# Turning queries and keys on TensorE in place of transposing DMAs, with a new order of stages

### What does this kernel compute?

```python
# x: (8, 256, 256); 32 query heads and 8 key/value heads of 8 elements; layernorm without gain
def attn(x, Wq, Wk, Wv, Wo, b_out):
    b, T, d = x.shape
    hd = HEAD_DIM
    q = (x @ Wq).reshape(b, T, N_HEADS, hd).transpose(0, 2, 1, 3)
    k = (x @ Wk).reshape(b, T, N_KV_HEADS, hd).transpose(0, 2, 1, 3)
    v = (x @ Wv).reshape(b, T, N_KV_HEADS, hd).transpose(0, 2, 1, 3)
    cos, sin = _rope_tables(T, hd)
    q = _apply_rope(q, cos, sin)
    k = _apply_rope(k, cos, sin)
    qg = q.reshape(b, N_KV_HEADS, N_GROUPS, T, hd)
    scores = jnp.einsum('bkgtd,bksd->bkgts', qg, k) / jnp.sqrt(jnp.asarray(hd, x.dtype))
    scores = jnp.where(causal[None, None, None, :, :], scores, jnp.asarray(-jnp.inf, x.dtype))
    attn = jax.nn.softmax(scores, axis=-1)
    ctx = jnp.einsum('bkgts,bksd->bkgtd', attn, v)
    ctx = ctx.reshape(b, N_HEADS, T, hd).transpose(0, 2, 1, 3).reshape(b, T, d)
    return ctx @ Wo + b_out

def ffn(x, w_router, wg, wu, wd, sg, su, sd):   # 8 experts, top 2 of sigmoid scores, inner size 640
    ...
    gate = jax.nn.silu(jnp.einsum('th,eih->tei', xt, wg))
    up = jnp.einsum('th,eih->tei', xt, wu)
    expert_out = jnp.einsum('tei,ehi->teh', gate * up, wd)
    out = jnp.einsum('te,teh->th', comb, expert_out)
    ...                                          # and two shared experts for every token

x = x + _layernorm(attn(_layernorm(x), Wq, Wk, Wv, Wo, b_out))
x = x + _layernorm(ffn(_layernorm(x), ...))
```

### What does the change do?

Each tile's queries and keys are turned by TensorE: three groups (q0, q1 and k) of eight 128x128 bf16 transposes, each group into one PSUM bank of the ring, and ScalarE copies each bank to QT or KT. The 32 transposing DMAs and their two pairs of semaphores go, and what waited for them waits for the groups or the copies. The tables of offsets, the order inside a step and the shares of steps in the tail are new as well.

```diff
@@ -43,22 +43,22 @@
 SCALE = 8 ** -0.5
 
 FRONT = {"f_stats": -94, "f_dev": -93, "f_qkv": -78, "f_taken": -79, "f_rope": -74, "f_first": -69, "f_second": -67, "f_third":
-         -63, "q": -56, "k": -57}
-FRONT0 = {"f_stats": -102, "f_dev": -93, "f_qkv": -75, "f_taken": -79, "f_rope": -75, "f_first": -69, "f_second": -68,
-          "f_third": -63, "q": -63, "k": -63}
-FRONT1 = {"f_stats": -102, "f_dev": -93, "f_qkv": -78, "f_taken": -79, "f_rope": -79, "f_first": -73, "f_second": -68,
-          "f_third": -65, "q": -57, "k": -56}
-BACK = {"b_turn": 47, "b_turned": 47, "b_out": 53, "b_taken": 53, "b_stats": 54, "b_dev": 55, "b_add": 59, "b_stats2": 61,
-        "b_dev2": 63, "b_norm2": 65, "b_turn2": 70, "b_high": 70, "b_low": 68, "b_route": 75, "b_kept": 75}
-ORDER = "a 2 x b d l s1 s0 m0 s2 w v W V t m1 s3 m2 T m3"
+         -66, "q1": -57, "q1_out": -57, "q0": -54, "q0_out": -56, "k": -50, "k_out": -50}
+FRONT0 = {"f_stats": -102, "f_dev": -93, "f_qkv": -78, "f_taken": -79, "f_rope": -75, "f_first": -69, "f_second": -68,
+          "f_third": -66, "q1": -59, "q1_out": -59, "q0": -56, "q0_out": -58, "k": -51, "k_out": -51}
+FRONT1 = {"f_stats": -102, "f_dev": -93, "f_qkv": -78, "f_taken": -79, "f_rope": -76, "f_first": -69, "f_second": -68,
+          "f_third": -66, "q1": -54, "q1_out": -55, "q0": -52, "q0_out": -54, "k": -47, "k_out": -47}
+BACK = {"b_turn": 46, "b_turned": 44, "b_out": 53, "b_taken": 53, "b_stats": 54, "b_dev": 55, "b_add": 59, "b_stats2": 61,
+        "b_dev2": 62, "b_norm2": 65, "b_turn2": 70, "b_high": 70, "b_low": 71, "b_route": 75, "b_kept": 75}
+ORDER = "a 2 x b d l s1 s0 s2 m0 v W V w t m1 m2 T s3 m3"
 
 
 PICKS = ((0, 14), (14, 2))
-TAILS = (3, 2, 1, 2, 2, 3, 1, 1, 3, 3, 1, 2, 1, 3)
+TAILS = (3, 2, 1, 3, 1, 3, 1, 2, 2, 2, 2, 2, 2, 2)
 RANK, TOKEN, ROWS0 = 11, 18, 19.0
 PICK = {3: [(0, 0)], 4: [(0, 1)], 5: [(0, 2), (0, 3), (0, 4)], 6: [(0, 5), (0, 6)], 7: [(0, 7), (0, 8)], 8: [(0, 9), (1, 0), (1,
         1)], 9: [(1, 2), (1, 3), (1, 4), (1, 5), (1, 6), (1, 7), (1, 8), (1, 9)]}
-CHOOSE = {9: [0, 1, 2], 10: [3, 4, 5, 6], 11: [7, 8], 12: [9, 10, 11, 12], 13: [13, 14], 14: [15], 15: [16, 17, 18], 16: [19],
+CHOOSE = {9: [0, 1, 2], 10: [3, 4], 11: [5, 6, 7, 8], 12: [9, 10, 11, 12], 13: [13, 14, 15], 14: [16, 17], 15: [18], 16: [19],
           17: [20], 18: [21, 22]}
 
 
@@ -242,7 +242,7 @@
     for s in stages:
         if s[0] == "ring":
             ring = list(s[1])
-        elif s[0] in ("mean", "f_qkv", "early", "late", "turn", "back", "b_turn", "b_out", "b_turn2", "b_route"):
+        elif s[0] in ("mean", "f_qkv", "q0", "q1", "k", "early", "late", "turn", "back", "b_turn", "b_out", "b_turn2", "b_route"):
             n = 2 if s[0] == "late" else 1
             b = min((b for b in ring if b + n - 1 in ring), key=lambda b: max(ring.index(b + m) for m in range(n)))
             wide = max(pair.get(b + m, 0) for m in range(n))
@@ -427,7 +427,6 @@
         full = [sem(f"full{b}") for b in range(8)]
         free = [sem(f"free{b}") for b in range(8)]
         d_x = [sem(f"d_x{b}") for b in range(NB)]
-        d_q, d_k = ([sem(f"d_{n}{T}") for T in range(2)] for n in "qk")
         d_nm = [sem(f"d_nm{a}") for a in range(2)]
         d_cf, d_wq, d_rp, d_cb, d_wo, d_bo, d_wr, d_cr, d_out = (
             sem(n) for n in ("d_cf", "d_wq", "d_rp", "d_cb", "d_wo", "d_bo", "d_wr", "d_cr", "d_out"))
@@ -502,11 +501,6 @@
             elif c >= 0:
                 e.wait_ge(h_lo, sum(not narrow(k) for k in range(c + 1)))
 
-        def turned_in(e, i):
-
-            e.wait_ge(d_q[i % 2], 16 * (i // 2 + 1))
-            e.wait_ge(d_k[i % 2], 16 * (i // 2 + 1))
-
         def read(e, key):
 
             if key in use:
@@ -558,7 +552,9 @@
 
             def turned(n):
                 for T in range(2):
-                    turned_in(e, 2 * (n // 8) + T)
+                    read(e, ("q0", 2 * (n // 8) + T))
+                    read(e, ("q1", 2 * (n // 8) + T))
+                    read(e, ("k", 2 * (n // 8) + T))
 
             def early(k):
 
@@ -619,6 +615,16 @@
                         t = mm(o, VZ[:, b % 4, kb, g // 2, 32 * m:32 * m + 32], PF[:, n % 3, at:at + n_q],
                                m + kb == 0, m == 1 and kb == 1)
                 t.then_inc(pv, 1)
+
+            def spread(key, ready, src):
+                i = key[1]
+                e.wait_ge(ready, i + 1)
+                e.wait_ge(d_cb, 16)
+                c = take(key)
+                o = bank(c).bitcast(BF16)
+                for n in range(8):
+                    t = eng.transpose(o[:, 128 * n:128 * n + 128], src(n), ident)
+                t.then_inc(full[c], 1)
 
             def up(c):
                 q, ic, n = CHUNKS[c]
@@ -744,6 +750,11 @@
                     for k in range(2):
                         t = mm(bank(c, 0, 384), XT[:, k, 128 * i:128 * i + 128], WQ[:, k, :], k == 0, k == 1)
                     t.then_inc(full[c], 1)
+                elif what in ("q0", "q1"):
+                    m = int(what[1])
+                    spread(s, q_4, lambda n: QC[:, i % 2, 16 * m + 2 * n:16 * m + 2 * n + 2, :].rearrange("p h d -> p (h d)"))
+                elif what == "k":
+                    spread(s, k_4,lambda n: KC[:, i % 2, n, :, :].rearrange("p u d -> p (u d)"))
                 elif what == "early":
                     early(i)
                 elif what == "late":
@@ -815,7 +826,7 @@
 
             for s in stages:
                 what, i = s[0], s[1]
-                made_by = {"f_taken": "f_qkv", "turned": "turn",
+                made_by = {"f_taken": "f_qkv", "q0_out": "q0", "q1_out": "q1", "k_out": "k", "turned": "turn",
                            "b_turned": "b_turn", "b_taken": "b_out", "b_high": "b_turn2", "b_kept": "b_route", "xt": "xt"}.get(what)
                 if made_by:
                     c, k = use[made_by, i]
@@ -825,6 +836,18 @@
                     e.wait_ge(r_a, i - 1)
                     e.wait_ge(v_1, i - 1)
                     eng.activation(RQ[:, i % 2, :], bank(c, 0, 384), ACT.Copy, scale=RS[:, i:i + 1]).then_inc(free[c], 1)
+                elif what in ("q0_out", "q1_out"):
+                    b, T, m = i // 2, i % 2, int(what[1])
+                    made(e, (what[0:2], i))
+                    e.wait_ge(scored, 16 * (b - 2))
+                    copy(QT[:, b % 3, 8 * m:8 * m + 8, 128 * T:128 * T + 128],
+                         bank(c).bitcast(BF16).rearrange("p (n t) -> p n t", t=128)).then_inc(free[c], 1)
+                elif what == "k_out":
+                    b, T = i // 2, i % 2
+                    kv = bank(c).bitcast(BF16).rearrange("p (n t) -> p n t", t=128)
+                    made(e, ("k", i))
+                    e.wait_ge(scored, 16 * (b - 2))
+                    copy(KT[:, b % 3, :, 128 * T:128 * T + 128], kv).then_inc(free[c], 1)
                 elif what == "turned":
                     made(e, ("turn", i))
                     for a in range(2):
@@ -862,7 +885,9 @@
                     else:
                         e.wait_ge(d_sh[m // 2], 16 if q == 0 else 32)
                     if q == 0:
-                        turned_in(e, 15)
+                        made(e, ("q0", 15))
+                        made(e, ("q1", 15))
+                        made(e, ("k", 15))
                         e.wait_ge(v_1, 16)
                     elif q == 1:
                         e.wait_ge(rt, 21)
@@ -930,12 +955,13 @@
                 eng.tensor_tensor(RR[:, T, :], RA[:, T, :], RB[:, T, :], ALU.add).then_inc(r_r, 1)
                 e.wait_ge(r_r, i + 1)
                 e.wait_ge(zero, 5)
-                e.wait_ge(d_q[T], 16 * (i // 2))
+                made(e, ("q0", i - 2))
+                made(e, ("q1", i - 2))
                 eng.tensor_copy(Q[:, :, 0:3, :], R[:, 0:32, :].unsqueeze(2).broadcast_to([P, 32, 3, 8])).then_inc(q_1, 1)
 
             def second(i):
                 T, r, vb, v, R, Rt, Q, K = parts_of(i)
-                e.wait_ge(d_k[T], 16 * (i // 2))
+                made(e, ("k", i - 2))
                 eng.tensor_copy(K[:, :, :, 1:6:2, :], R[:, 32:40, :].unsqueeze(2).unsqueeze(3).broadcast_to([P, 8, 2, 3, 8])).then_inc(k_1, 1)
                 e.wait_ge(q_1, i + 1)
                 eng.tensor_tensor(Rt[:, 0:32, :], R[:, 0:32, :], Q[:, :, 0, :], ALU.subtract).then_inc(q_2, 1)
@@ -1468,19 +1494,7 @@
             shared(0, 0)
             for s in stages:
                 what, i = s[0], s[1]
-                if what == "q":
-                    b, T = i // 2, i % 2
-                    e.wait_ge(q_4, i + 1)
-                    e.wait_ge(scored, 16 * (b - 2))
-                    eng.dma_start_transpose(QT[:, b % 3, :, 128 * T:128 * T + 128],
-                                            QC[:, T, :, :].rearrange("p h d -> p (h d)")).then_inc(d_q[T], 16)
-                elif what == "k":
-                    b, T = i // 2, i % 2
-                    e.wait_ge(k_4, i + 1)
-                    e.wait_ge(scored, 16 * (b - 2))
```

(4 more changed lines are left out.)

### Where does the old version spend its time?

The page is one execution under the profiler, slowest core; times in us unless marked ns, Lnnn a source line. Parts: engine busy times, 40 slices in busy tenths (PEclk is TensorE's granted clock), DMA queues, the critical chain, the costliest instruction groups (busy, mean ns, idle before and its releaser), DMA issues.

```text
span 698.7 us, 13666 instructions
## 1 busy us (share of the span) xinstructions
PE 639.1 (91%) x5164; PEld 492.1 (70%) x5164; DVE 569.8 (82%) x1222; ACT 373.2 (53%) x653; POOL 303.9 (44%) x441
## 2 busy tenths in 40 slices
PE   4187899999998998999998999999999999899994
PEld 2023344555454554888887999999999999788883
DVE  3699999999999996567878888888888888458885
ACT  1004455565555677444335777877777877422230
POOL 4204344545444557100136454454454440078854
PEclk9568999999999999999999999999999999999997
DMA  9922233532232100000038687678776774032311
GB/s 296 261 48 46 49 63 55 74 69 56 64 70 57 40 18 12 14 17 1 6 129 312 205 268 243 220 262 263 246 263 229 244 250 144 9 91 84 98 54 53
DMA packets 79664, 87.02 MB, mean 125 GB/s; under 512 B 54224, under 2 KB 69072, under 8 KB 79600
## 3 DMA queue, kind: packets, MB, share of 16 engines
q0 software_dynamic: 11872, 54.53, 23.6%
q1 hardware_dynamic: 67312, 30.97, 18.0%
q10 hardware_dynamic: 416, 0.66, 0.3%
HBM read 63.86 MB, written 9.31 MB: 105 GB/s over the span
## 4 chain that ended last, share of the span: by engine, by line
PE 65%; DVE 26%; issue 3%; ACT 2%; POOL 2%; DMA 1%; SPq 1%; another core or an unknown queue 0%; DVEq 0%; POOLq 0%; ACTq 0%
PE PS L529 62%; DVE NM L969 8%; DVE NM L965 4%; DVE QC L934 1%; PE PS L727 1%; PE PS L540 1%; DVE RR L930 1%; ACT WH L814 1%; DVE RA L923 1%; DVE YY L913 1%; DVE X L1259 1%; DVE RT L941 1%; SPq L1475 1%; DVE QC L948 1%; DVE BN L1231 1%
## 5 line engine op out<-in xcount | busy, mean ns | idle before, releaser
L1194 DVE TENSOR_TENSOR HF<-SS,PS 128x256 f32<-128x256 f32 (+2 forms) x141 | 68.7, 487 | 71.3 <-PE PS L529 34.8
L1282 DVE TENSOR_TENSOR WL<-RAW,WH 128x768 fp32r<-128x768 f32 x125 | 118.3, 960 | 5.9 <-ACT WH L814 5.5
L836 ACT ACTIVATE PF<-PS 128x1536 f32<-128x1536 f32 x64 | 92.8, 1450 | 49.5 <-PE PS L529 49.3
L878 ACT ACTIVATE SS<-PS 128x256 f32<-128x256 f32 (+2 forms) x141 | 62.0, 439 | 89.3 <-PE PS L529 79.1
L529 PE MATMUL PS<-WH,HH 128*128 128x256 f32 x355 | 103.1, 291 | 5.7 <-DVE ACC L1204 3.1
L1393 POOL TENSOR_SCALAR_AFFINE_SELECT PF<-PF 128x512 f32<-128x512 f32 x128 | 80.3, 651 | 60.0 <-ACT PF L836 60.0
L814 ACT ACTIVATE WH<-RAW 128x768 fp32r<-128x768 f32 x125 | 103.0, 841 | 0.0
L529 PE MATMUL PS<-WL,HH 128*128 128x256 f32 x355 | 100.3, 282 | 0.0
L529 PE MATMUL PS<-WH,HL 128*128 128x256 f32 x355 | 100.3, 282 | 0.0
L814 ACT ACTIVATE HH<-HF 128x256 fp32r<-128x256 f32 (+1 forms) x120 | 58.1, 484 | 78.3 <-DVE HF L1194 71.8
L529 PE MATMUL PS<-XGH,WH 128*128 128x256 f32 x320 | 90.4, 282 | 0.8
(11 more groups left out here) (193 smaller groups left out, 1439.9 us busy)
## 6 DMA issues: line engine op xcount, KB each, us to landing
ys<-YO SPq DMA_DIRECT2D x16, 256.0 KB
RAW<-in_wsh SPq DMA_DIRECT2D x4, 768.0 KB, 6.7
X<-in_x SPq DMA_DIRECT2D x8, 256.0 KB, 6.5
XT<-in_xt SPq DMA_DIRECT2D x8, 256.0 KB, 6.6
xn<-YY SPq DMA_DIRECT2D x16, 128.0 KB, 1.7
out<-X SPq DMA_DIRECT2D x16, 128.0 KB
ys<-YO SPq DMA_DIRECT2D x7, 128.0 KB
RAW<-in_wsh SPq DMA_DIRECT2D x2, 384.0 KB, 7.5
```

Source lines behind the costliest of these rows:

```text
L836: eng.activation(PF[:, i % 3, :], PS[:, 0:1536], ACT.Exp, scale=SCALE).then_inc(expd, 1)
L878: eng.activation(ss, both(i, bank(b))[0], ACT.Silu).then_inc(free[b] if dense(i) else silu, 1)
L1194: eng.tensor_tensor(hf, ss, both(c, bank(b))[1], ALU.mult).then_inc(free[b], 1)
L1282: eng.tensor_tensor(WL[q % 2][:, c], RAW[raw_of(q)][:, c], WH[q % 2][:, c].bitcast(F32), ALU.subtract).then_inc(w_lo, 1)
```

### What were the times without the change?

| what | value |
| --- | --- |
| median of 3 runs | 703.11 us |
| the profiled execution | 701.22 us, span 698.7 us |
| busy over the span | TensorE 639.1, its weight loader 492.1, VectorE 569.8, ScalarE 373.2, GpSimd 303.9 us |
| 0 to 60 us | TensorE 33.71, VectorE 38.98, ScalarE 7.86 us; granted TensorE clock 0.72 |
| 60 to 200 us | TensorE 130.19, VectorE 138.11, ScalarE 78.26 us |
| 200 to 255 us | TensorE 52.45, VectorE 51.45, ScalarE 33.08 us |
| 255 to 300 us | TensorE 41.30, VectorE 28.05, ScalarE 28.69 us |

### What was predicted before the run?

The prediction took VectorE's row maxima and casts to bound the middle of attention. From 703 us it took 6 to 8 us for the start and added 3 to 8 us for the middle: about 700 us, range 688 to 717.

### Faster or slower?

Slower: a run takes 0.92% more time than it did.

The changed kernel takes 709.42 us (median of 20 runs, 705.54 to 713.86) where the kernel before takes 702.51 us (20 runs, 698.85 to 705.45). The ratio is 1.0092, with a 95% interval of 1.0072 to 1.0112: 6.9 us slower by the medians, clear of noise. The profiled execution took 709.97 us, with a span of 708.1 us.

What follows compares the result with a forecast made beforehand.

Steps and rivals of the forecast that it cites:

- What bounds the middle: Attention, 60 to 200 us: VectorE, busy 138.11 of 140 us, sets the pace; TensorE is about 90% loaded.
- The step that failed: Middle of attention: 19 to 34 us of transposes against 13 us or somewhat more to spare on TensorE; plus 3 to 8 us.
- What was added: TensorE in attention: 384 transposes, eight taking 0.5 to 0.9 us; about 38 of 48 groups between 60 and 200 us.
- The other side: Middle of attention: a group costs 0.9 us, TensorE becomes the bound, excess about 20 us, total 716 us; chance of slower 0.37.
- ScalarE's copies: ScalarE, 60 to 200 us: 48 copies of 128x1024, about 1 us each, 39 us there; 117 of 140 us busy, which fits.
- The start: Before 30 us: first scores some 5 us earlier without the transposing DMAs, VectorE loses idle time; minus 5 to 8 us.
- Order and tails: End of attention: the new order and tails move it by 1 or 2 us, either way.
- The sum: Whole kernel: 703 less 6 to 8, plus 3 to 8, about 700 us, range 688 to 717.

### Why was the prediction wrong?

The kernel was forecast at 700 us, most likely faster; it takes 709.42 us against 702.51. The main cause is TensorE in attention, which runs in 64 steps (one key/value head of one batch, with one exp on ScalarE), 8 to a batch. In 8 middle steps (29.6 us before) the chain of work of the changed kernel consists of TensorE alone, and six groups of eight transposes take 3.4 us of it (two of 0.55 and one of 0.61 us in each half). The rest of TensorE's work in those steps is 31.55 - 3.4 = 28.1 us, 1.5 us less than the same steps took before with VectorE as the bound. So 1.5 us of the transposes fitted into TensorE's slack and 1.9 us came on top: 7.0 us between steps 16 and 48. Another 1.9 us were lost between steps 8 and 16, and those the transposes' matmuls don't explain (see below).

- **What bounds the middle.** The prediction took VectorE as the bound (busy 138 of 140 us from 60 to 200 us) and TensorE as about 90% loaded. VectorE as the bound holds in the trace of before. In the changed kernel VectorE is busy 133 and TensorE 135 of 140 us, and TensorE is the bound.
- **The step that failed** is the overlap in this stage. The prediction counted 13 us of waits of TensorE's weight loader, "or somewhat more", as room for the transposes, and from 19 to 34 us of new work it made "plus 3 to 8 us", since part would fall into waits booked as "issue". Neither was room of that size. What TensorE could take without becoming the bound was 1.5 us in 8 middle steps, about 7 us in 140. In the kernel before it was busy 28.41 of 29.60 us of such steps, and 9.8 of the 140 us idle. The loader's waits booked as "issue" hardly gave way: from 60 to 200 us they are 42.9 us before and 38.9 us after (26.0, 6.4, 4.7 and 1.8), while the chain of the changed kernel's middle steps is TensorE alone. The stage lost 9.5 us from the first to the last exp, 8.9 of them between steps 8 and 48.
- **What was added** was mis-sized as well, to the other side. A group was estimated at 0.5 to 0.9 us, and 0.55 to 0.61 was measured on the chain. But the prediction put 38 of the 48 groups between 60 and 200 us, and only 27, counted by their copies, lie there (14 before, 7 after): six in 8 steps of 30 us. So the new work was 27 times 0.57, 15 us, not 19 to 34. It is luck that 38 groups of 0.57 us less 13 us give 9 us, about what was lost: with the right count the same subtraction gives 2 us. The loss is explained by 15 us of work and 7 us of room.
- **The other side.** The strongest way to a slower kernel was named with this very mechanism, TensorE as the bound of the middle, at 716 us. The mechanism came true; its excess of 20 us did not, as both the cost of a group and their number were lower.
- **That the transposes cause it** was tried by leaving seven of eight away with all copies kept: 8 middle steps shrank from 31.55 to 30.54 us, which is 1.0 of the 1.9 us, and steps 8 to 48 from 155.65 to 151.87 us. VectorE was then busy 29.90 of 30.5 us and on the chain again. The other 0.9 us stay open. They lie between VectorE, busy 0.6 us longer than before, the copies, and the transposes that were left.
- **The tables of offsets and order** are not the cause in the middle: put into the kernel with the DMAs they left it at 29.64 us for 8 steps, and the transposes with the old tables are 8.2 us slower than with the new ones in steps 8 to 48. Between steps 8 and 16 it is otherwise: before 28.02 us, the new tables alone 30.42, the whole change 29.92, with seven of eight transposes left away still 29.83, and the transposes with the old tables 31.36. So the transposes' matmuls don't make those 1.9 us under the new tables, and the tables alone would be enough to; what does make them stays open.
- **ScalarE's copies** were predicted at 1 us each and to fit; they took 1.02 us, and as words of 4 bytes 0.60 us, which shortened 8 middle steps by 0.2 us and steps 8 to 48 by 1.55 us. They fit, but a second copy of each doesn't: made twice, they cost 13.1 us in steps 8 to 48. The Trainium skill ("ScalarE: Activation LUTs", the section on what a table load costs) puts an ACTIVATE with immediate scale and bias at 186 ns and 0.833 ns an element; worked out, that is an estimate of 1.04 us for 1024 elements and 0.61 us for 512, and the traces agree with 1.02 and 0.60 us.
- **The start** was said to bring 5 to 8 us, 6 to 8 in the sum. The first score matmul does start 6.2 us earlier (25.23 against 31.47 us), but the first exp only 4.75 us earlier: TensorE's clock stood at its lower level, 1.2 GHz (granted 0.50), from 29 to 38 us, after TensorE had been busy 4.3 of the 6 us before, and there three groups of the next tile, 1.04 us each, ran between the first score matmuls.
- **Order and tails** were to move the end of attention by 1 or 2 us. Put into the kernel with DMAs, the tables made the last exp 2.7 us later. But they also move the router's work in the experts, which the prediction passed over: it put everything behind attention at nothing. At the handover from the shared to the routed experts the profiled execution lost another 4.6 us.
- **The sum.** All three missed to the same side: the start gave 4.75 us instead of 6 to 8, the middle cost 9.5 instead of 3 to 8, and the handover, not in the sum, cost 4.6 in the profiled execution.

The stretches of 4 us around the longest wait at the handover, before and then after: busy time of TensorE, its weight loader, VectorE, ScalarE and GpSimd, then granted clock, DMA share and GB/s:

```profile
378.00:382.00 4.00, 0.88 (x8) 0.67 (x7) 4.00 (x10) 2.60 (x6) 1.73 (x2) 1.00 0.94 354
382.00:386.00 4.00, 4.00 (x36) 4.00 (x35) 2.88 (x6) 1.98 (x5) 2.08 (x3) 1.00 0.95 351
```

```profile
384.00:388.00 4.00, 0.91 (x8) 0.67 (x6) 3.17 (x7) 3.16 (x6) 0.72 (x2) 0.88 0.93 347
388.00:392.00 4.00, 3.13 (x15) 3.16 (x16) 2.59 (x7) 0.69 (x2) 1.78 (x3) 0.50 0.67 215
392.00:396.00 4.00, 4.00 (x28) 4.00 (x28) 1.69 (x3) 1.78 (x5) 1.69 (x2) 0.77 0.57 179
```

And the end of that wait on TensorE in the changed kernel:

```profile
388.87 0.55 PE L523 MATMUL PS<-WH,HH 128*128 128x256 f32 x1 [3.96 <-DVE ACC L1230]
```

Before, TensorE waited 3.12 us there and kept its full clock, 2.4 GHz. In the changed kernel it waited 3.96 us, after a shorter wait of 0.47 us, was busy only 0.91 us in the 4 us from 384 us on, and came back at half of the clock. With only the router's places put back, the four chunks of the shared experts' first layer at the start of the handover took 16.96 us again instead of 18.19, but the clock still fell, to 0.68, and the median, 709.59 us, was no lower. Each part of the change alone lost time there too. The kernel with DMAs and the new tables took 7.1 us more than before from the last exp to the end and came back at a clock of 0.50, the one with transposes and the old tables 5.6 us more and 0.57. So the loss belongs to no one part of the change, and how the 4.6 us divide between the router's places, the landing of the gathered weights and the clock stays open. By the medians the change costs 6.9 us and by the last exp 4.8, so about 2 us is an estimate of what the handover cost on average.

### What carries over to other kernels?

When work moves from a DMA to an engine, take that engine's room from the steps themselves: the time of the bound less the engine's own time, in the same steps. Here TensorE had 1.5 us left in 29.6, the new work was 3.4, and the difference came back in every 8 middle steps. The waits of its weight loader are not that room, neither those for other engines nor those booked as "issue". Count the pieces of new work by the period in which they repeat (six groups in 30 us make 27 or 28 in 140, not 38); two wrong terms can cancel and hide each other. And doubling a suspected cost shows the next limit, not the present one: halve it or take it away to learn what it costs now.

### What did the runs show of the hardware?

A group of eight 128x128 bf16 transposes, from its first matmul to the next instruction on TensorE at full clock (0.46 and 0.54 us, 58 to 68 ns a transpose):

```profile
179.35 0.62 PE L626 MATMUL PS<-CB,QC 128*128 128x128 bf16 x8
179.81 0.38 PE L523 MATMUL PS<-CB 128*128 128x512 bf16 x1
...
185.68 0.61 PE L626 MATMUL PS<-CB,KC 128*128 128x128 bf16 x8
186.22 0.86 PE L523 MATMUL PS<-PF,VZ 128*32 128x256 f32 x16
```

The Trainium skill ("TensorE: Matmul & The Clock Gate", the section on the back-to-back issue gap) has a sustained spacing of about 81 ns for matmuls of 128 columns with their weight loads; here the measurement, 58 to 68 ns, decides.

The clock at the start was higher too. Before (first two rows), TensorE had nothing to do from 20 to 31.4 us, and its granted clock stood at 0.50 until 44.4 us; the changed kernel (last two) was busy 9.61 us of the first stretch and had 0.80 and 0.71. The clock is the third number from the end.

```profile
20.00:31.40 11.40, 0.00 (x0) 0.00 (x0) 6.76 (x24) 0.58 (x1) 1.77 (x5) 0.50 1.09 260
31.40:44.40 13.00, 12.25 (x49) 3.83 (x49) 10.20 (x19) 0.00 (x0) 0.25 (x1) 0.50 0.34 65
```

```profile
20.00:31.40 11.40, 9.61 (x65) 4.73 (x64) 10.56 (x29) 5.42 (x7) 2.13 (x6) 0.80 0.27 110
31.40:44.40 13.00, 12.31 (x76) 5.70 (x76) 11.22 (x26) 4.20 (x6) 1.03 (x3) 0.71 0.01 2
```

What an instruction of VectorE takes depends on where the order puts it against GpSimd's causal mask. Between steps 24 and 32 two casts of the keys (KC) went from 0.34 to 0.51 us each and two additions (X) from 0.60 to 0.73 us, while two normalizations (YY) went from 0.67 to 0.40 us. In the changed kernel the first four start during the mask and the last two behind or at its end. In sum the durations of VectorE's instructions there grew only from 34.6 to 34.8 us (they overlap). The rest of the 0.6 us by which its busy time grew is less overlap of neighbouring instructions. In the kernel before, YY started during the mask and ended 0.14 us after it; in the changed one, the same instruction started behind the mask:

```profile
113.95 1.22 POOL L1393 TENSOR_SCALAR_AFFINE_SELECT PF<-PF 128x512 f32<-128x512 f32 x2
...
114.64 0.67 DVE L913 TENSOR_SCALAR YY<-X,MV,RS 128x256 f32<-128x256 f32 x1
```

```profile
126.29 1.23 POOL L1419 TENSOR_SCALAR_AFFINE_SELECT PF<-PF 128x512 f32<-128x512 f32 x2
...
127.71 0.40 DVE L938 TENSOR_SCALAR YY<-X,MV,RS 128x256 f32<-128x256 f32 x1
```

The Trainium skill ("SBUF — State Buffer", the section "SBUF: two separate sides") describes a port pair that VectorE and GpSimd share as an exclusive lock: of a GpSimd instruction that reads SBUF, as the mask does, and one of VectorE that has two inputs in SBUF or runs in a two-port mode, the one that starts first holds the pair to its end and the other waits. That YY ends 0.14 us after the mask agrees with it, if YY runs in such a mode, which no run here shows. Not every start during the mask is slow: YY at 232.47 us in the kernel before, 0.41 us after the start of a mask, took 0.40 us, and the pair of masks 1.30 us instead of 1.22. Across the runs YY took 393 to 787 ns. No wait is booked for it.
